# A graph network stack: the softmax shares' product given all 128 rows, and the engines' orders laid out anew

**Profile.** One profiled execution on the slowest core, in us unless ns is written; L12 is line 12 of the kernel. 1 busy time (PEld: TensorE's weight loads), 2 busy tenths in 40 slices (PEclk: granted clock), 3 DMA queues, 4 the chain that ended last, 5 costly groups with the idle time before them and its releaser, 6 DMA issues. The chain is left out here.

```text
span 569.7 us, 15301 instructions
## 1 busy us (share of the span) xinstructions
PE 550.8 (97%) x4309; PEld 401.1 (70%) x4309; DVE 516.9 (91%) x2412; ACT 450.8 (79%) x1292; POOL 327.7 (58%) x568
## 2 busy tenths in 40 slices
PE   7999999999999999999999999999999999999873
PEld 3656677777777777777777777777777777778652
DVE  6799999999999999999999999999999999999983
ACT  4689788887888888888888888888888788777743
POOL 1677666555555656565565656555565655565645
PEclk9899999999999999999999999999999999999995
DMA  8622020110211012121101212120100000000012
GB/s 328 244 87 94 2 94 1 42 54 2 76 58 43 34 56 75 58 75 57 55 32 47 75 58 76 56 64 30 40 20 20 21 20 20 20 12 28 20 39 92
DMA packets 17417, 33.14 MB, mean 58 GB/s; under 512 B 1715, under 2 KB 10166, under 8 KB 17334
## 3 DMA queue, kind: packets, MB, share of 16 engines
q1 hardware_dynamic: 17046, 31.63, 16.9%
q10 hardware_dynamic: 288, 0.52, 0.2%
HBM read 23.76 MB, written 8.39 MB: 56 GB/s over the span
## 5 line engine op out<-in xcount | busy, mean ns | idle before, releaser
L834 PE MATMUL bank<-w_hi,xt 128*128 128x256 f16 (+3 forms) x1792 | 401.8, 297 | 4.2 <-ACT xt L579 2.0
L834 PE MATMUL bank<-w_lo,xt 128*128 128x256 f16 (+3 forms) x896 | 262.4, 297 | 0.0
L834 PEld LDWEIGHTS bank<-w_hi,xt 128*128 128x128 f16 x1792 | 172.8, 98 | 72.7 <-issue 3.5
L420 POOL TENSOR_TENSOR rstd<-veps,minus_half 128x4 f32<-128x4 f32 x78 | 79.9, 1025 | 100.1 <-DVE veps L711 88.4
L435 POOL TENSOR_TENSOR x<-x,s 128x256 f32<-128x256 f32 x64 | 48.1, 752 | 124.4 <-ACT s L492 124.4
L834 PEld LDWEIGHTS bank<-w_lo,xt 128*128 128x128 f16 x896 | 87.9, 98 | 33.7
L600 DVE BATCH_NORM_STATS2 bst<-x 128x6 f32<-128x256 f32 x256 | 101.4, 411 | 0.1
L614 DVE SCALAR_TENSOR_TENSOR x<-bank,pcol,x 128x256 f32<-128x256 f32 x128 | 55.5, 473 | 2.9 <-PE bank L834 1.4
L554 ACT ACTIVATE y<-bank 128x256 f32<-128x256 f32 x64 | 24.5, 383 | 37.7 <-PE bank L834 37.7
L529 ACT ACTIVATE xt<-bank 128x256 f16<-128x256 f32 x64 | 24.5, 383 | 29.8 <-PE bank L875 29.5
L429 POOL TENSOR_TENSOR s<-s,bias 128x256 f32<-128x256 f32 x64 | 47.8, 747 | 0.0
(11 more groups left out here) (121 smaller groups left out, 1211.8 us busy)
## 6 DMA issues: line engine op xcount, KB each, us to landing
x<-in_x SPq DMA_DIRECT2D x16, 512.0 KB, 4.9
out_x<-x SPq DMA_DIRECT2D x32, 256.0 KB, 2.3
xt_f<-in_x_t SPq DMA_DIRECT2D x15, 512.0 KB, 4.3
adj<-in_adj_t SPq DMA_DIRECT2D x16, 256.0 KB, 4.5
x<-in_w ACTq DMA_DIRECT2D x2, 256.0 KB, 4.2
xt_f<-in_x_t SPq DMA_DIRECT2D x2, 256.0 KB, 4.5
adj<-in_w1a SPq DMA_DIRECT2D x1, 512.0 KB, 6.1
adj<-in_wqk SPq DMA_DIRECT2D x1, 512.0 KB, 8.1
```

Of the source, the lines that this page charges most:

```text
L420: gp.tensor_tensor(rstd[:, 1:5, t], veps[:, 1:5, t], minus_half[:], ALU.pow).then_inc(rstd_done, 1)
L834: m = mm(dst, left(a), right(b), start=first and n == 0, stop=last and n == 2, skip_group_check=True)
```

**Old kernel.**

- time, median of 3 runs: 571.5 us (571.33 to 571.88)
- profiled execution, its own time: 571.61 us
- span of its trace: 569.7 us
- granted TensorE clock, mean: 0.984
- TensorE busy: 550.8 us (97%), 4309 matmuls
- TensorE weight load busy: 401.1 us (70%)
- VectorE busy: 516.9 us (91%)
- ScalarE busy: 450.8 us (79%)
- GpSimd busy: 327.7 us (58%)
- all DMA: 33.14 MB, mean 58 GB/s

**Computes.**

```python
# layer 0: relu(cat([x, (adj @ x) / max(deg, eps)]) @ W.T)
# layer 1: alpha = adj * exp(leaky_relu(sj + si + ab)); T = alpha / rowsum(alpha)
#          relu(sum_k (T^k x) @ Wk[k] + bk[k]),  k = 0, 1, 2
# layer 2: q, k = split(x @ Wqk); w = scale * mask * sum(q * (adj @ (k * mask)), -1)
#          softmax(w, axis=1)[:, :, None] * (x @ Wv)
# layer 3: q, k = split(x @ W_qk.T); w = sum(scale * (q @ k.T) * adj, -1)
#          softmax(w, axis=1) * (x @ W_v.T)
x = layernorm(x + layer(x))      # four times
```

**Change tried.**

`pexp` and `pdiag` get 128 partitions instead of four. GpSimd fills both with zeros at the start, ScalarE and VectorE go on writing the first four rows, and the product that brings the shares back runs over all 128 rows. Beside this, the operations of all four compute engines stand in another order within the stage: on TensorE the three short products of layer 3 (64 columns) come after the turning of layer 1 instead of before the second `alpha` product, the turning of the logits comes last in the stage, and the turnings of layer 2 and layer 3's `qk` product trade places; on GpSimd, ScalarE and VectorE the list begins at another operation, some operations pass into the neighbouring stage, and some change places. The preparation of the weights stands at other stages, and one stage is added at the end of the loops.

```diff
-FIRST, LAST = HEAD - 1, G + OUT + 1
+FIRST, LAST = HEAD - 1, G + OUT + 2
...
-HI3 = 5
+HI3 = 8
...
-LO3 = 10
+LO3 = 8
...
-        pexp = sb("pexp", [4, 2, P])
+        pexp = sb("pexp", [P, 2, P])
...
-        pdiag = sb("pdiag", [4, 2, 4])
+        pdiag = sb("pdiag", [P, 2, 4])
...
+            gp.memset(pexp[:], 0.0).then_inc(zeros_ready, 1)
+            gp.memset(pdiag[:], 0.0).then_inc(zeros_ready, 1)
...
# GpSimd, order in a stage, before:
#   rstd(s-2), x+relu (RES1), s1+bias, x+relu (L0), nb(s-2), alpha = adj*ex (MIX1 at s), nat2 low
# after:
#   x+relu (RES1, g of s-2), nb(s-3), x+relu (L0, g of s-2), alpha = adj*ex (MIX1 at s-1),
#   nat2 low (g of s-2), s1+bias, rstd(s-2)
...
-                    sc.activation(pexp[:, k % 2, :], b_ay[0:4, SOFT:SOFT + P], ACT.Exp, bias=nmax[:, k, :],
+                    act.wait_ge(zeros_ready, 2)
+                    sc.activation(pexp[0:4, k % 2, :], b_ay[0:4, SOFT:SOFT + P], ACT.Exp, bias=nmax[:, k, :],
                                   accum_out=psums[:, k, :]).then_inc(pexp_done, 1)
...
-                    v.tensor_scalar(pdiag[:, k % 2, :], ident[0:4, 0:4], pinv[:, k, :], 1.0 / SCALE,
+                    dve.wait_ge(zeros_ready, 2)
+                    v.tensor_scalar(pdiag[0:4, k % 2, :], ident[0:4, 0:4], pinv[:, k, :], 1.0 / SCALE,
...
# TensorE:
             for s in range(FIRST, LAST):
-                if (g := at(s, DOT3)) is not None:
-                    pe.wait_ge(k_lo, g + 1)
-                    split_product(b_l3[:, 2 * ATT:3 * ATT], lambda h: a16[:, g % NA, h, :], lambda h: k16[:, g % 2, h, :],
-                                  True).then_inc(ak_done, 1)
                 if (g := at(s - 1, MIX1)) is not None:
                     pe.wait_ge(z1_done, g + 1)
                     mm(b_mix[:, 0:D], alpha[:, g % 2, :], s1[:, g % 2, D:2 * D], start=True, stop=True).then_inc(tz_done, 1)
...
                     t.then_inc(turn1_done, 1)
+                if (g := at(s, DOT3)) is not None:
+                    pe.wait_ge(k_lo, g + 1)
+                    split_product(b_l3[:, 2 * ATT:3 * ATT], lambda h: a16[:, g % NA, h, :], lambda h: k16[:, g % 2, h, :],
+                                  True).then_inc(ak_done, 1)
...
                 if (k := set_at(s - 1)) is not None:
 
                     pe.wait_ge(pdiag_done, sets_before(s))
                     mm(b_ay[:, SOFT + P:SOFT + P + 4], pexp[:, k % 2, :], pdiag[:, k % 2, :], start=True, stop=True)\
                         .then_inc(p_turned, 1)
...
-                if (k := set_at(s)) is not None:
-                    wait(pe, h0_done, s - L0 + 1)
...
-                    turn(b_ay[0:4, SOFT:SOFT + P], logits[:, k, :], ident[:]).then_inc(logits_turned, 1)
...
                     times_x(b_l2[:, 0:D], lambda h, c: xt2[:, g % XT2, 2 * h + c, :], w2, 0, D).then_inc(xm_done, 1)
+                if (k := set_at(s)) is not None:
+                    wait(pe, h0_done, s - L0 + 1)
...
+                    turn(b_ay[0:4, SOFT:SOFT + P], logits[:, k, :], ident[:]).then_inc(logits_turned, 1)
```

More of the change, by code:

```diff
@@ L63 @@
 HI2 = 3
-HI3 = 5
+HI3 = 8
 MEAN_V2 = 2
 M2 = 3
[L67 to L71, removed]
+MEAN3 = 4
+SCORES = 2
+LO1B = 1
+LO1A = 1
+BIAS = 3
 SUM_QK2 = 2
-CENTRE_V2 = 3
+CENTRE_V2 = 2
 LO2 = 5
 CENTRE3 = 3
-LO3 = 10
+LO3 = 8
 XTF = 4 * QUAD
@@ L329, in gnn_stack @@
         pinv_done = sem("pinv_done")
+        zeros_ready = sem("zeros_ready")
         pdiag_done = sem("pdiag_done")
@@ L408, in _ @@
             for s in range(FIRST, LAST):
+                if (g := at(s - 2, RES1)) is not None:
+                    pool.wait_ge(relu1_done, g + 1)
+                    gp.tensor_tensor(x[:, g, :], x[:, g, :], s1[:, g % 2, 0:D], ALU.add).then_inc(res_done[1], 1)
+                if 0 <= s - 3 < G + STAT3:
+                    t = col(s - 3)
+                    pool.wait_ge(rstd_done, s - 2)
+                    for n in (1, 0):
+                        gp.tensor_scalar(nb[:, n, t:t + 1], mv[:, 3 + n, t, 0:1], rstd[:, 3 + n, t:t + 1], -1.0,
+                                         ALU.mult, ALU.mult).then_inc(nb_done, 1)
+                if (g := at(s - 2, L0)) is not None:
+                    if g % QUAD == 0:
+                        pool.wait_ge(x_loaded[g // QUAD % 4], 16 * (g // QUAD // 4 + 1))
+                    pool.wait_ge(relu0_done, g + 1)
+                    gp.tensor_tensor(x[:, g, :], x[:, g, :], s0[:, g % 2, 0:D], ALU.add).then_inc(res_done[0], 1)
+                if (g := at(s - 1, MIX1)) is not None:
+                    r = g % 2
+                    pool.wait_ge(ex_done, g + 1)
+                    wait(pool, ty_done, g - 1)
+                    gp.tensor_tensor(alpha[:, r, :], adj[:, g, :], ex[:, r, :], ALU.mult).then_inc(alpha_done, 1)
+                if (g := at(s - 2, RES1)) is not None:
+                    pool.wait_ge(hi2_done, g + 1)
+                    gp.tensor_tensor(nat2[:, g % NAT2, 1, :], x[:, g, :], nat2[:, g % NAT2, 0, :], ALU.subtract)\
+                        .then_inc(lo2_done, 1)
+                if (g := at(s - 1, MIX1)) is not None:
+                    if g == 0:
+                        pool.wait_ge(bias_ready, 1)
+                    pool.wait_ge(s1_done, g + 1)
+                    gp.tensor_tensor(s1[:, g % 2, 0:D], s1[:, g % 2, 0:D], bias1[:], ALU.add).then_inc(biased_done, 1)
                 if s == CENTRE_QK2:
@@ L420, in _ @@
                     gp.tensor_tensor(rstd[:, 1:5, t], veps[:, 1:5, t], minus_half[:], ALU.pow).then_inc(rstd_done, 1)
[L421 to L452, removed]
         @block.scalar
@@ L461, in _ @@
             for s in range(FIRST, LAST):
[L462 to L465, removed]
+                if (g := at(s, L0)) is not None:
+                    act.wait_ge(xw0_done, g + 1)
+                    if g == 0:
+                        act.wait_ge(const_ready, CONSTS)
+                    sc.activation(s0_hi[:, g % 2, 0:D], b_xw0[:, D:2 * D], ACT.Copy, scale=1.0 / SCALE)\
+                        .then_inc(s0_hi_done, 1)
+                if (g := at(s + 1, HEAD)) is not None:
                     if g == 2:
@@ L473, in _ @@
                                   scale=X_SCALE).then_inc(xt0_hi, 1)
[L474 to L481, removed]
@@ L490, in _ @@
[L490 to L501, removed]
@@ L502, in _ @@
[L502 to L525, removed]
+                if s == HI1A:
+                    act.wait_ge(w1a_loaded, 16)
+                    sc.activation(w1[0][:, :, 0:2 * D], w1a_f, ACT.Copy, scale=SCALE).then_inc(w1a_hi, 1)
@@ L554, in _ @@
                     sc.activation(y1[:, g % 2, 0:D], b_y1[:, 0:D], ACT.Copy, scale=1.0 / SCALE).then_inc(y1_done, 1)
-                if (g := at(s, L0)) is not None:
-                    act.wait_ge(s0_lo_done, g + 1)
-                    wait(act, res_done[0], g - 1)
-                    sc.activation(s0[:, g % 2, :], b_xw0[:, 0:D], ACT.Copy, scale=1.0 / (X_SCALE * SCALE))\
-                        .then_inc(s0_done, 1)
+                if s == HI1B:
+                    act.wait_ge(w1b_loaded, 16)
+                    sc.activation(w1[0][:, :, 2 * D:3 * D], w1b_f, ACT.Copy, scale=SCALE).then_inc(w1b_hi, 1)
+                if (g := at(s, RES1)) is not None:
+                    act.wait_ge(h1_done, g + 1)
+                    sc.activation(s1[:, g % 2, 0:D], s1[:, g % 2, 0:D], ACT.Relu).then_inc(relu1_done, 1)
                 if (g := at(s, OUT)) is not None:
@@ L565, in _ @@
                                   scale=rstd[:, ROW[3], t:t + 1]).then_inc(out_done, 1)
+                if (g := at(s, TURN2)) is not None:
+                    act.wait_ge(turn2_done, g + 1)
+                    wait(act, v_done[2], g + 1 - XT2)
+                    sc.activation(xt2[:, g % XT2, :, :].rearrange("p c n -> p (c n)"), b_turn2[:], ACT.Copy)\
+                        .then_inc(xt2_done, 1)
+                if s == HEAD:
+                    for c in range(C):
+                        act.wait_ge(w0_loaded[c], 16)
+                        sc.activation(w0[0][:, c, :], w0_f[:, c, :], ACT.Copy, scale=SCALE).then_inc(w0_ready, 1)
                 if s == HI3:
@@ L575, in _ @@
                                   scale=rstd[:, ROW[2], t:t + 1]).then_inc(qk_saved, 1)
-                if (g := at(s, TURN2)) is not None:
-                    act.wait_ge(turn2_done, g + 1)
-                    wait(act, v_done[2], g + 1 - XT2)
-                    sc.activation(xt2[:, g % XT2, :, :].rearrange("p c n -> p (c n)"), b_turn2[:], ACT.Copy)\
-                        .then_inc(xt2_done, 1)
+                if s == HI2:
+                    act.wait_ge(m2_done, 1)
+                    sc.activation(w2_f[:, :, 0:D], b_l2[:].rearrange("p (c e) -> p c e", c=C), ACT.Copy)\
+                        .then_inc(w2_hi, 1)
+                    act.wait_ge(w2_hi, 1)
+                    act.wait_ge(wv2_centred, 2)
+                    sc.activation(w2[0][:], w2_f, ACT.Copy, scale=SCALE).then_inc(w2_hi, 1)
@@ new lines, in _ @@
```

(220 more changed lines are left out.)

134 lines of the change are left out of this document (28 added, 106 removed).

**Effect.** Faster: a run takes 2.4% less time than it did.

The changed kernel takes 557.73 us, the median of 4 executions (556.98 to 558.17), against 571.42 us of the kernel before beside it: 13.7 us less, a ratio of 0.9757 (95% interval 0.9742 to 0.9773). Its profiled execution took 557.94 us with a span of 556.1 us, 13.6 us less than the span before.

What follows compares the result with a forecast made beforehand. The prediction took TensorE to bound the full stages. Gains of 5.3 us (128-row product) and 2.4 us (order), with start and end unchanged, made 571.5 - 7.7, about 564.0 us, between 558.0 and 571.0.

Steps and rivals of the forecast that it cites:

- What bounds the kernel: Full stages: TensorE busy from 200 to 300 us at full clock, VectorE behind it at 93.8 of 100 us.
- The shares' product: On TensorE: with all 128 rows its load goes beneath the product ahead; 5.3 us taken over 34 sets.
- this middle: 5.3 us for the 128-row product, between 7.5 us (load hidden) and 3.1 us (only the gap ahead goes).
- The order's term: On TensorE: short products moved from before the second alpha product can give 4.7 us; half, 2.4 us, taken.
- The way to the other side: VectorE or ScalarE's conversions come later; TensorE waits 0.2 us in 64 stages, 12.8 us, about 576.5 us; slower: chance 0.14.

**Why the prediction named the right places and was too small.**

The measured outcome is 13.7 us less (571.4 to 557.7 us, a ratio of 0.9757, 0.9742 to 0.9773). The main cause is the product that brings the softmax shares back to 128 partitions: over four rows it broke the overlap of weight loads with the products around it, over all 128 rows it does not. With this part of the change alone the kernel took 562.9 us, 9.0 us less than before; with only this part undone in the changed kernel it took 567.4 us, 9.7 us more than the 557.7 us. The second cause is the move of three 64-column products away from a float32 product whose load they could not cover: alone it gave 567.6 us, 4.3 us less.

- **What bounds the kernel was right.** TensorE fills the full stages before and after at full clock; two stages take 16.56 us before and 16.12 us after.
- **The direction and both places were right.** The prediction said that time is won only where TensorE's starts move closer together, and named the shares' product and the second product with `alpha`. These two edits alone, with every other order as before, also bring two stages to 16.12 us.
- **The shares' product was sized too small.** The prediction worked out 0.22 us per set, 7.5 us in 34 sets, if the load goes beneath the product ahead, 3.1 us if only the gap ahead goes, and took the middle, 5.3 us. The trace shows that the place fell from 0.40 to 0.15 us, 0.25 us in 34 sets or 8.5 us, and the run with this part alone gave 9.0 us. The step that failed is this middle, which had no row behind it. The load indeed goes beneath the product ahead. The load of the product behind also runs ahead of its product again, which the prediction had not counted: it left 0.18 us for the place, and 0.15 us was measured.
- **The order's term was halved without need.** This is the second step that failed. The prediction read 4.7 us from the difference between the two `alpha` products (43.2 against 38.5 us) and took 2.4 us, since the short products might uncover loads in their new place. They did not: they cost 0.08 us before and 0.09 us after, and the second `alpha` product fell to 38.4 us. The run with this move alone gave 4.3 us.
- **The sum fell short with them.** 5.3 + 2.4 = 7.7 us was predicted; the two parts alone gave 9.0 and 4.3 us, 13.3 of the 13.7 us measured. In the full stages they add up: two stages are 0.28 us shorter with the 128 rows alone, 0.16 us with the move alone, and 0.44 us with both. Had the prediction kept its own two terms whole, 7.5 + 4.7 = 12.2 us would have given 559.3 us, inside its range, which ended at 558.0 us. Most of the 1.6 us from there to the result is what the shares' product gave beyond that, 9.0 instead of 7.5 us.
- **The way to the other side did not come.** VectorE was to make TensorE wait in the full stages. TensorE waited for nothing there: VectorE's busy time per 100 us fell from 93.8 to 92.4 us.
- **The rest of the new orders is at most a small part.** With four rows kept and the short products moved, the kernel with all its other old orders took 567.6 us and the one with all the new ones 567.4 us, on one chip and at like clocks (0.983 to 0.989). With 128 rows the same step is less certain: with the two edits alone the kernel took 560.0 us (0.9795, 0.9768 to 0.9822), 2.3 us above the changed kernel, while the full stages were equally long. These two were not run side by side, and their mean granted clocks differ (0.980 to 0.988 against 0.987 to 0.992); the two executions with 0.988 lie 1.0 us apart. The kernel before alone spread over 3 us with the mean clock (569.4 us at 0.996, 572.4 us at 0.982). Whether the new orders shorten the ramps by some 1 us was not settled.

That the four-row product breaks the overlap is shown; why is not. With four rows the load path, which brings weights into TensorE, stood idle for 0.21 us ahead of the load, and so it did with 64 rows, where the place cost 0.41 us and the kernel took 571.3 us beside 570.9 us (one execution of each). VectorE's slow writes of the diagonal (a median of 472 ns before, 218 ns after) are not the reason: with the 128 rows alone they took 482 ns, and the gap was gone; with four rows in the new order they took 218 ns, and the gap was there. The Trainium skill, "TensorEngine Tiling (Array Packing)", section "Key Properties", says that a change of the tiling mode drains TensorE; the gaps at four and at 64 rows agree with that (0.21 us of idle load path), though no trace names the mode. The Trainium skill, "TensorE: Matmul & The Clock Gate", section "Why this matters for your kernels", has a single matmul on 32 rows take the time of one on 128 rows; no run here has 32 rows or a product by itself, but between full products this case shows 0.40 us for four rows and 0.41 us for 64 against 0.15 us for 128, and for such a stream the measurement decides.

**What to carry to other kernels.**

Where a TensorE stream is the bound, look for a product on fewer than 128 rows between full ones: idle time of the load path ahead of it and a load that starts together with the product behind it are its marks, and here, filling the rows with zeros that are written once took both away. Place a float32 product behind a product long enough to cover its load, and read the price of a place from the distances between starts; a term that two rows give in full should not be halved unless a row speaks against it.

**What the runs showed of the hardware.**

- 64 rows cost as much as four: 0.41 and 0.40 us between full products, against 0.15 us with 128 rows.
- Few columns of weights were not dear. The turning of the logits loads 128 rows by 4 columns, and costs 0.11 us for its 128 moving columns with no gap around it (292.86 to 292.97 in the changed kernel):

```profile
292.76 0.09 PEld L997 LDWEIGHTS bank<-ident,logits 128*4 128x4 f32 x1
292.86 0.27 PE L997 MATMUL bank<-ident,logits 128*4 128x128 f32 x1
292.87 0.30 PEld L857 LDWEIGHTS bank<-s,alpha 128*128 128x128 f32 x2
292.97 0.60 PE L857 MATMUL bank<-s,alpha 128*128 128x256 f32 x2
```

- This 128-column product in float32 covers the load behind it as well as a 256-column product in float16 does: the second `alpha` product takes 0.44 us behind it (292.97 to 293.41) and 0.43 us behind the 256-column product of the stages without a turning (301.05 to 301.48).
